# High and low parts of the attention outputs made per token tile, and the output product waiting for its own half

## The chip, the cores and the metric

The kernel runs on one core of one Trainium2 chip. The metric is the device time of one execution in microseconds (us); the number quoted for a kernel is the median of several runs. A core has engines that run their own instruction streams side by side and wait for one another by semaphores: TensorE (PE in the profile, its weight loads PEld), VectorE (DVE), ScalarE (ACT), GpSimd (POOL) and SyncE (SP), which here issues all the DMAs.

## The reference, cut to what matters

Four sequences of 2048 tokens with 512 features pass through one pre-norm block. The attention is between the 16 heads of one token (not between tokens), and the feed-forward part has 64 groups of 16 hidden units.

```python
x = x + attn(layernorm(x))      # q = x@Wq, latent = x@Wdown, kv = latent@Wup, rope on q and k
                                # att = softmax(q_h . k_g / sqrt(32)) over the heads g of the same token
                                # out = (att @ v).reshape(B, T, 512) @ Wout + bout
x = x + ffn(layernorm(x))       # s = x@Win, h = relu(s*W1 + b1), g = sum_h h*W2 + b2, g@Wout + bout
```

The step that the change touches is `out @ Wout`. The kernel computes such products in three passes on 32-bit data rounded for TensorE: it splits each operand into a high part (the rounded value) and a low part (what the rounding left), and adds high x high, high x low and low x high.

## The kernel before, in words

The 8192 tokens are cut into 32 blocks of 256 tokens, and each block into two tiles of 128 (`TILES` = 2, index `t`). The work on a block is staged over several steps of a software pipeline of 35 steps. Step `s` does the scores' softmax and the head outputs of block s-1, the latent, q, k and v products of block s, the output product of block s-2, the feed-forward part of block s-3, and prepares block s+1 and s+2. The steps 6 to 29 run in a hardware loop, two steps unrolled; the others are written out; the last two output stages stand in `tail`. Every engine has its own order by hand inside a step, which is what sets the order of the work:

- TensorE in step s: scores (L946), latent (L960), transposes of the second norm (L922), q product tile 0 (L977), feed-forward input (L988), q product tile 1, the k and v products (L1016: first k, then v), `out_product` tile 0 and tile 1 (L1031, 12 matmuls each), hidden sums (L1002), transposes of the first norm (L922), head outputs (L1044), feed-forward output (L1058).
- ScalarE: ..., the biased feed-forward input (L633), the first four of eight `relus` (L601), `outputs_hi` (L555), the last four `relus`, the first norm of the next block (L562), two sums of squares and sums, `g_high` (L642), ...
- GpSimd: first norm factors, `normalise` of the probabilities (L453), `outputs_lo` (L461), the bias adds of k and q (L419), a mean, the bias add of v, the second norm's factors (L408 to L413), two residual adds (L470, L478).
- VectorE: ..., turns of k, q tile 1, v rows and v (L738, L766), `add_x1` with the residual add (L822) and the norm statistics (L825) of each tile, `g_low` (L811), ...
- SyncE: `o_heads` (four DMAs that bring the head outputs back from DRAM with features on the partitions), the next `x`, the diagonal copies `p_diag` and `k_diag`, then the stores.

The data of the change: `o_heads` is [128, q, c, t, d] in SBUF, 1024 values a partition, for both tiles. `outputs_hi` copies it, rounded and with its dimensions reordered, into `oT[HI]` [128, c, t, q, j] (semaphore `oT_hi`, one increment a block). `outputs_lo` waits for that, subtracts it from `o_heads` and writes `oT[LO]` (semaphore `oT_split`, one increment a block). `out_product(b, t)` waits for `oT_split` of the block, and its 12 matmuls use `oT[HI][:, c, t]` and `oT[LO][:, c, t]`, that is tile t alone. `outputs_hi` of the next block waits for `y_done` of both tiles, so a buffer isn't written while TensorE still reads it.

Of the kernel before, what the change touches and what calls it, by code (L numbers as in the profile page):

```python
# [33 lines left out]
F32 = mybir.dt.float32  # L34
F32R = mybir.dt.float32r
ALU = mybir.AluOpType
# [4 lines left out]
TILES = 2  # L41
# [20 lines left out]
def preln_block(nc, x, Wq, bq, Wdown, bdown, Wup, bup, Wout, bout,  # L62
# [11 lines left out]
    with ExitStack() as ctx:  # L74
        def sb(name, shape, dt=F32):
            return ctx.enter_context(nc.sbuf_tensor(name, shape, dt))

        def sem(name):
            return ctx.enter_context(nc.semaphore(name))
# [54 lines left out]
        o_heads = sb("o_heads", [P, QUAD, KC, TILES, DH])  # L134
        oT = [sb(f"oT_{n}", [P, KC, TILES, QUAD, DH], F32R) for n in ("hi", "lo")]
# [87 lines left out]
        oT_hi = sem("oT_hi")  # L223
        oT_split = sem("oT_split")
# [24 lines left out]
        HI, LO = 0, 1  # L249
        PASSES = ((HI, HI), (HI, LO), (LO, HI))  # L250

        def by_quadrant(turned):

            return turned[:, :, :, :, :].rearrange("p c t q j -> p q (c t) j")

        def live(b):

            return not isinstance(b, int) or 0 <= b < BLOCKS
# [5 lines left out]
        def wait_block(eng, signal, per_block, b):  # L264

            if not isinstance(b, int):
                eng.wait_ge(signal, b * per_block + per_block)
            elif b >= 0:
                eng.wait_ge(signal, (min(b, BLOCKS - 1) + 1) * per_block)

        def wait_bank(pe, *users):


            for signal, per_block, b in users:
                if live(b):
                    wait_block(pe, signal, per_block, b)
                    return
# [23 lines left out]
        def _(sp):  # L301
            def step(s, par):

                if live(s - 2):
                    wait_block(sp, o_moved, 16, s - 2)
                    wait_block(sp, oT_split, 1, s - 3)
                    for head in range(QUAD):
                        sp.dma_start(o_heads[DH * head:DH * head + DH].rearrange("p q c t d -> p q (c t d)"),
                                     o_dram.rearrange("(q d) (h n) -> h d q n", q=QUAD, h=QUAD)[head]).then_inc(o_in, 16)

                if live(s + 2):
                    wait_block(sp, xn_ready, TILES, s)
                    sp.dma_start(x_tok[par][:, :, :], x_blocks[s + 2]).then_inc(x_in[par], 16)

                if live(s - 1):
                    wait_block(sp, x1_ready, TILES, s - 3)
                    sp.dma_start(x_res[1 - par][:, :, :], x_blocks[s - 1]).then_inc(xres_in[1 - par], 16)


                if live(s - 1):  # L320
                    wait_block(sp, p_turned, TILES, s - 1)
                    for c in range(C):
                        for odd in range(2):
                            rows = slice(32 * c + H * odd, 32 * c + H * odd + H)
                            sp.dma_start(p_diag[rows, c, odd].rearrange("p t q r h -> p (t q r h)"),
                                         pT[rows, odd].rearrange("p t q r h -> p (t q r h)")).then_inc(pdiag_in, 16)

                if live(s):
                    wait_block(sp, k_ready, 1, s)
                    for quad in range(QUAD):  # L330
                        rows = slice(DH * quad, DH * quad + DH)
                        sp.dma_start(k_diag[rows, quad % ROW_TILES].rearrange("p t j g -> p (t j g)"),
                                     k_col[rows].rearrange("p t j g -> p (t j g)")).then_inc(kdiag_in, 16)

                if live(s - 1):
                    wait_block(sp, o_evacuated, TILES, s - 1)
                    wait_block(sp, o_in, 16 * QUAD, s - 2)
                    sp.dma_start(o_dram, o_quad[:, :, :, :, :].rearrange("p q c t d -> p (q c t d)")).then_inc(o_moved, 16)

                if live(s - 3):  # L340
                    wait_block(sp, out_summed, TILES, s - 3)
                    sp.dma_start(out_blocks[s - 3], out_tok[1 - par][:, :, :]).then_inc(stored[1 - par], 16)
# [29 lines left out]

            sp.wait_ge(diag_zeroed, 2)
            run_steps(sp, lambda: step(0, 0), step)
            for b in range(2):
                sp.wait_ge(stored[b], 16 * (BLOCKS // 2))
# [16 lines left out]
        def _(pool):  # L393
# [63 lines left out]
            def outputs_lo(b):  # L457

                wait_block(pool, o_in, 16 * QUAD, b)
                wait_block(pool, oT_hi, 1, b)  # L460
                nc.gpsimd.tensor_tensor(by_quadrant(oT[LO]), o_heads[:, :, :, :, :].rearrange("p q c t d -> p q (c t) d"),  # L461
                                        by_quadrant(oT[HI]).bitcast(F32), ALU.subtract).then_inc(oT_split, 1)

            def ln2(b):
                rstd(b, ln2_var, mean_var2, ln2_eps, rstd2, ln2_rstd, shift2, ln2_shift)
# [25 lines left out]
            def step(s, par):  # L491
                if live(s + 1):
                    ln1_factors(s + 1)
                if live(s - 1):
                    normalise(s - 1)
                if live(s - 2):
                    outputs_lo(s - 2)
                if live(s):
                    add_bias(s, k_turned, k_col, bk_col, k_ready)
                    add_bias(s, q_turned, q_col, bq_col, q_ready)  # L500
                if live(s + 2):
                    ln1_center(s + 2)
                if live(s):
                    add_v_bias(s)
                if live(s - 2):
                    ln2(s - 2)
                if at(s, 1):
                    pool.wait_ge(tables_in, 16 * TABLE_DMAS)
                    w2_diagonals()
                if live(s - 1):  # L510
                    x_plus_bout(s - 1, 1 - par)
                if live(s - 2):
                    x1_plus_bout2(s - 2, par)

            def tail(e, f):

                outputs_lo(f)
                ln2(f)
                x1_plus_bout2(f, f % 2)
# [8 lines left out]
        def _(act):  # L528
# [22 lines left out]
            def outputs_hi(b):  # L551

                wait_block(act, o_in, 16 * QUAD, b)
                wait_block(act, y_done, TILES, b - 1)
                nc.scalar.copy(by_quadrant(oT[HI]),  # L555
                               o_heads[:, :, :, :, :].rearrange("p q c t d -> p q (c t) d")).then_inc(oT_hi, 1)

            def ln_apply(b, src, rstd_sb, shift, shift_ready, dst, ready):

# [97 lines left out]
            def step(s, par):  # L657
# [19 lines left out]
                if live(s - 2):  # L677
                    outputs_hi(s - 2)
# [15 lines left out]
            def tail(e, f):  # L694

                ln2_apply(e, e % 2)
                outputs_hi(f)
                copy_hi(e, x2T_done, x2T[HI], x2T_hi, BANK_OT)
                ffn_input_biased(e)
                relus(e, 0)  # L700
                relus(e, 1)
                ln2_apply(f, f % 2)
                copy_hi(f, x2T_done, x2T[HI], x2T_hi, BANK_OT)
                g_high(e)
                ffn_input_biased(f)
                relus(f, 0)
                relus(f, 1)
                g_high(f)
# [200 lines left out]
        def _(pe):  # L909
            def wait_half(signal, b, i):  # L910
                pe.wait_ge(signal, b * 2 + (i + 1))

            def weights(b, count):

                if isinstance(b, int) and b == 0:
                    pe.wait_ge(weights_lo, count)
# [104 lines left out]
            def out_product(b, t, *bank_users):  # L1021

                weights(b, W_O)
                wait_block(pe, oT_split, 1, b)
                if live(b + 2):
                    wait_half(q_turned, b + 2, t)
                else:
                    wait_bank(pe, *bank_users)
                for n, (a, w) in enumerate(PASSES):
                    for c in range(KC):  # L1030
                        last = nc.tensor.matmul(ps[:, BANK_S + t, :], oT[a][:, c, t].rearrange("p q j -> p (q j)"), wo[w][:, c, :],  # L1031
                                                start=(n + c == 0), stop=(n == 2 and c == KC - 1))
                last.then_inc(y_done, 1)
# [109 lines left out]
```

## Time and profile before

| | us |
|---|---|
| median of 3 runs (lowest, highest) | 907.27 (906.16, 907.96) |
| the profiled execution: its own time | 903.74 |
| the profiled execution: span from first to last instruction | 902.0 |

| engine | busy us | share of the span | instructions |
|---|---|---|---|
| PE (matmuls) | 825.0 | 91% | 10496 |
| PEld (weight loads, beside the matmuls) | 687.0 | 76% | 10496 |
| DVE | 675.4 | 75% | 1006 |
| ACT | 550.6 | 61% | 1129 |
| POOL | 615.3 | 68% | 559 |

A profile's line names the engine, the line of the kernel, the operation, the tiles written and read, and the shape. Idle time stands in square brackets with the instruction that ended it (the releaser). Matmuls overlap, so the time from one start to the next tells more than their durations. All times within a trace count from the first instruction of the span.

### The profile page before, as it was taken

To read this page: it belongs to the slowest core of one execution; us is meant where nothing else is said; L and a number is where in the kernel's file an instruction comes from. 1 tells how busy PE (TensorE), PEld (TensorE's weight loads), DVE (VectorE), ACT (ScalarE), POOL (GpSimd) and SP (SyncE) were. 2 spreads that over 40 slices of the span, in tenths; PEclk is the share of its full clock that TensorE was granted. 3 is DMA by queue.
4 is the path that set the end of the run, shared out by engine and by line. 5 is a ranking of instruction groups with operands and counts; after the bars stand their busy time and mean duration, and the time that the engine had idled before them with its cause. 6 is when DMAs were issued, how large, how long until landed. Compare 5 with 4: busy or idle time off the path is not lost.

```text
span 902.0 us, 26360 instructions
## 1 busy us (share of the span) xinstructions
PE 825.0 (91%) x10496; PEld 687.0 (76%) x10496; DVE 675.4 (75%) x1006; ACT 550.6 (61%) x1129; POOL 615.3 (68%) x559
## 2 busy tenths in 40 slices
PE   4879999999999999999999999999999999998645
PEld 3768887787888778888888788888778788877534
DVE  4698787788878778887777788778778887877412
ACT  5646566656755666676566657755665676554333
POOL 3588778667667776766777677667766766767330
PEclk9989999999999999999999999999999999999877
DMA  8344443344344334444433344444334444443111
GB/s 241 109 129 133 141 125 116 107 153 149 130 143 146 101 105 132 151 130 143 145 116 115 107 151 143 134 143 134 107 102 144 151 128 144 125 115 105 62 60 48
DMA packets 59173, 114.21 MB, mean 127 GB/s; under 512 B 16000, under 2 KB 32896, under 8 KB 59136
## 3 DMA queue, kind: packets, MB, share of 16 engines
q1 hardware_dynamic: 59136, 113.70, 41.2%
q8 instruction: 26, 0.43, 0.2%
q14 instruction: 11, 0.09, 0.0%
HBM read 54.93 MB, written 33.55 MB: 98 GB/s over the span
## 4 chain that ended last, share of the span: by engine, by line
PE 56%; POOL 17%; issue 13%; ACT 8%; DVE 3%; DMA 1%; POOLq 0%; ACTq 0%; SPq 0%; DVEq 0%
PE ps L1031 21%; POOL oT_lo L461 8%; PE ps L977 7%; PE ps L1002 7%; PE ps L922 4%; PE ps L1044 4%; ACT h_ffn L601 4%; PE ps L960 4%; PE ps L988 3%; POOL x1b L478 3%; PE ps L946 3%; PE ps L1058 2%; ACT oT_hi L555 2%; POOL prob L453 2%; POOL rstd L445 1%
## 5 line engine op out<-in xcount | busy, mean ns | idle before, releaser
L642 ACT ACTIVATE g_parts<-ps,b_col 64x128 fp32r<-64x128 f32 x64 | 23.3, 363 | 188.1 <-PE ps L1002 187.3
L601 ACT ACTIVATE h_ffn<-s_ffn,b_col,w_col 128x256 f32<-128x256 f32 x256 | 132.8, 591 | 2.9
L453 POOL TENSOR_TENSOR prob<-prob,p_rsum 128x512 f32<-128x512 f32 x64 | 66.8, 1064 | 85.9 <-DVE p_rsum L795 85.9
L461 POOL TENSOR_TENSOR oT_lo<-o_heads,oT_hi 128x1024 fp32r<-128x1024 f32 x32 | 76.8, 2400 | 59.3 <-ACT oT_hi L555 59.3
L1031 PE MATMUL ps<-wo_hi,oT_hi 128*128 128x512 f32 x256 | 74.2, 412 | 36.7 <-POOL oT_lo L461 36.7
L1031 PEld LDWEIGHTS ps<-wo_hi,oT_hi 128*128 128x128 f32 x256 | 46.6, 192 | 58.0 <-issue 29.7
L419 POOL TENSOR_TENSOR k_col<-k_col,bk_col 128x1024 f32<-128x1024 f32 x32 | 77.3, 2415 | 15.6 <-DVE k_col L738 15.6
L822 DVE TENSOR_TENSOR x<-ps,x_res 128x512 f32<-128x512 f32 x64 | 44.3, 691 | 54.5 <-PE ps L1031 54.5
L738 DVE STREAM_TRANSPOSE k_col<-ps 128x512 f32<-128x512 f32 x64 | 64.3, 1080 | 24.9 <-PE ps L1016 24.8
L419 POOL TENSOR_TENSOR q_col<-q_col,bq_col 128x1024 f32<-128x1024 f32 x32 | 77.3, 2414 | 1.3 <-DVE q_col L738 1.3
L419 POOL TENSOR_TENSOR v_col<-v_col,bv_col 128x1024 f32<-128x1024 f32 x32 | 77.3, 2417 | 0.0
L470 POOL TENSOR_TENSOR x_res<-x_res,bo_row 128x1024 f32<-128x1024 f32 x32 | 76.7, 2398 | 0.0
L478 POOL TENSOR_TENSOR x1b<-x,bo_row 128x1024 f32<-128x1024 f32 x32 | 76.2, 2382 | 0.0
L977 PE MATMUL ps<-wq_hi,xT_hi 128*128 128x512 f32 x256 | 72.2, 404 | 0.0
L1031 PE MATMUL ps<-wo_lo,oT_hi 128*128 128x512 f32 x256 | 70.7, 399 | 0.0
L1031 PE MATMUL ps<-wo_hi,oT_lo 128*128 128x512 f32 x256 | 70.2, 396 | 0.0
L977 PE MATMUL ps<-wq_hi,xT_lo 128*128 128x512 f32 x256 | 69.2, 392 | 0.0
L1002 PEld LDWEIGHTS ps<-h_ffn,w_diag 128*64 128x64 f32 x1024 | 56.8, 139 | 16.0 <-issue 10.9
L977 PE MATMUL ps<-wq_lo,xT_hi 128*128 128x512 f32 x256 | 68.8, 391 | 0.0
L1002 PE MATMUL ps<-h_ffn,w_diag 128*64 128x128 f32 x1024 | 64.9, 280 | 4.1 <-ACT h_ffn L601 2.7
L738 DVE STREAM_TRANSPOSE q_col<-ps 128x512 f32<-128x512 f32 x64 | 66.1, 1032 | 3.2 <-PE ps L977 3.1
L1044 PE MATMUL ps<-p_diag,v_rows 128*32 128x128 f32 x2048 | 64.0, 278 | 3.1 <-DMA p_diag<-pT 3.1
(115 smaller groups left out, 2123.1 us busy)
## 6 DMA issues: line engine op xcount, KB each, us to landing
x_tok<-in_L_attn_x_dram SPq DMA_DIRECT2D x32, 512.0 KB, 4.1
k_diag<-k_col SPq DMA_DIRECT2D x128, 128.0 KB, 2.4
x_res<-in_L_attn_x_dram SPq DMA_DIRECT2D x32, 512.0 KB, 4.8
o_dram<-o_quad SPq DMA_DIRECT2D x32, 512.0 KB, 2.7
o_heads<-o_dram SPq DMA_DIRECT2D x128, 128.0 KB, 3.0
out_dram<-out_tok SPq DMA_DIRECT2D x32, 512.0 KB, 3.4
p_diag<-pT SPq DMA_DIRECT2D x256, 32.0 KB, 1.9
h_ffn<-in_L_attn_Wq_dram SPq DMA_DIRECT2D x1, 1024.0 KB, 9.3
```

What stands on the lines that cost most here:

```text
L419: nc.gpsimd.tensor_tensor(v, v, bias_col[:, :].unsqueeze(1).to_broadcast([P, TILES * 32, H]), ALU.add).then_inc(ready, 1)
L453: nc.gpsimd.tensor_tensor(prob[:, t], prob[:, t], p_rsum[:, t, :].unsqueeze(2).to_broadcast([P, QUAD * R, H]), ALU.mult).then_inc(p_ready, 1)
L461: nc.gpsimd.tensor_tensor(by_quadrant(oT[LO]), o_heads[:, :, :, :, :].rearrange("p q c t d -> p q (c t) d"), by_quadrant(oT[HI]).bitcast(F ...
L470: nc.gpsimd.tensor_tensor(x_res[par][:, :, :], x_res[par][:, :, :], bo_row[:, :].unsqueeze(1).to_broadcast([P, TILES, D]), ALU.add).then_i ...
L478: nc.gpsimd.tensor_tensor(x1b[par][:, :, :], x1[:, :, :], bo2_row[:, :].unsqueeze(1).to_broadcast([P, TILES, D]), ALU.add).then_inc(x1b_re ...
L601: last = nc.scalar.activation(h_ffn[:, n, :], s_ffn[:, :], ACT.Relu, bias=b1_col[:, n:n + 1], scale=w1_col[:, n:n + 1])
L738: nc.vector.transpose(col[:, t].rearrange("p j h -> p h j"), ps[:, bank + t, :].rearrange("p (h d) -> p h d", d=DH)).then_inc(turned, 1)
L822: nc.vector.tensor_tensor(x1[:, t, :], ps[:, BANK_S + t, :], x_res[par][:, t, :], ALU.add).then_inc(x1_ready, 1)
L977: last = nc.tensor.matmul(ps[:, BANK_S + t, :], xT[a][:, c, tok], wq[w][:, c, :], start=(n + c == 0), stop=(n == 2 and c == KC - 1))
L1002: last = nc.tensor.matmul(ps[M * t:M * t + M, BANK_OT + t, 0:P], w2_diag[:, n, :], h_ffn[:, n, P * t:P * t + P], start=(n == 0), stop=(n = ...
L1031: last = nc.tensor.matmul(ps[:, BANK_S + t, :], oT[a][:, c, t].rearrange("p q j -> p (q j)"), wo[w][:, c, :], start=(n + c == 0), stop=(n ...
L1044: last = nc.tensor.matmul(ps[rows, BANK_O + t, :].rearrange("p (c r o h) -> p c r o h", c=C, o=2, h=H)[:, :, pair], v_rows[:, t, quad, pai ...
```

## The change

`outputs_hi` and `outputs_lo` become loops over the two token tiles: each tile's half of `o_heads` (512 values a partition) has an instruction of its own, with a semaphore increment of its own. GpSimd's half t waits for ScalarE's half t. `out_product(b, t)` waits for the count of its own half, where it waited for the whole block. SyncE's wait before the next `o_heads` DMAs counts two increments a block. The reordering of dimensions stays; the access pattern is that of one tile.

```diff
-        def by_quadrant(turned):
+        def of_tile(turned, t):
 
-            return turned[:, :, :, :, :].rearrange("p c t q j -> p q (c t) j")
+            return turned[:, :, t].rearrange("p c q j -> p q c j")
...
-                    wait_block(sp, oT_split, 1, s - 3)
+                    wait_block(sp, oT_split, TILES, s - 3)
...
             def outputs_lo(b):
 
                 wait_block(pool, o_in, 16 * QUAD, b)
-                wait_block(pool, oT_hi, 1, b)
-                nc.gpsimd.tensor_tensor(by_quadrant(oT[LO]), o_heads[:, :, :, :, :].rearrange("p q c t d -> p q (c t) d"),
-                                        by_quadrant(oT[HI]).bitcast(F32), ALU.subtract).then_inc(oT_split, 1)
+                for t in range(TILES):
+                    pool.wait_ge(oT_hi, b * 2 + (t + 1))
+                    nc.gpsimd.tensor_tensor(of_tile(oT[LO], t), o_heads[:, :, :, t, :], of_tile(oT[HI], t).bitcast(F32),
+                                            ALU.subtract).then_inc(oT_split, 1)
...
-                nc.scalar.copy(by_quadrant(oT[HI]),
-                               o_heads[:, :, :, :, :].rearrange("p q c t d -> p q (c t) d")).then_inc(oT_hi, 1)
+                for t in range(TILES):
+                    nc.scalar.copy(of_tile(oT[HI], t), o_heads[:, :, :, t, :]).then_inc(oT_hi, 1)
...
             def out_product(b, t, *bank_users):
 
                 weights(b, W_O)
-                wait_block(pe, oT_split, 1, b)
+                wait_half(oT_split, b, t)
```

## Rows read from the trace of the kernel before

**Rows 1.** Waits by engine and line: total us, times, longest
```profile
PE ps L1031 <- POOL oT_lo L461: 36.7, 31, 7.4
```

**Rows 2.** Timeline of one steady step, the output path: start, duration, engine, line
```profile
398.63 1.03 ACT L555 CAST oT_hi<-o_heads 128x1024 fp32r<-128x1024 f32 x1
399.80 2.41 POOL L461 TENSOR_TENSOR oT_lo<-o_heads,oT_hi 128x1024 fp32r<-128x1024 f32 x1 [1.87 <-ACT oT_hi L555]
401.14 0.40 PE L1016 MATMUL ps<-wv_hi,lat_v_lo 128*128 128x512 f32 x1
402.34 1.19 PE L1031 MATMUL ps<-wo_hi,oT_hi 128*128 128x512 f32 x4 [0.80 <-POOL oT_lo L461]
403.36 1.08 PE L1031 MATMUL ps<-wo_lo,oT_hi 128*128 128x512 f32 x4
405.20 1.07 PE L1031 MATMUL ps<-wo_hi,oT_hi 128*128 128x512 f32 x4
```

**Rows 3.** Timeline of TensorE, first and last of 29 regular waits
```profile
88.55 0.40 PE L1016 MATMUL ps<-wv_hi,lat_v_lo 128*128 128x512 f32 x1
89.66 1.21 PE L1031 MATMUL ps<-wo_hi,oT_hi 128*128 128x512 f32 x4 [0.72 <-POOL oT_lo L461]
...
819.25 1.21 PE L1031 MATMUL ps<-wo_hi,oT_hi 128*128 128x512 f32 x4 [0.72 <-POOL oT_lo L461]
```

**Rows 4.** Timeline of TensorE in step 2, v product into output product
```profile
66.75 0.39 PE L1016 MATMUL ps<-wv_hi,lat_v_lo 128*128 128x512 f32 x1
66.98 1.07 PE L1031 MATMUL ps<-wo_hi,oT_hi 128*128 128x512 f32 x4
67.90 1.08 PE L1031 MATMUL ps<-wo_lo,oT_hi 128*128 128x512 f32 x4
```

**Rows 5.** Groups by line and shape, whole span: busy us, mean ns
```profile
L587 ACT CAST w2o_hi<-out_tok 128x512 fp32r<-128x512 f32 x1 | 0.6, 620 | 0.0
L453 POOL TENSOR_TENSOR prob<-prob,p_rsum 128x512 f32<-128x512 f32 x64 | 66.8, 1064 | 85.9 <-DVE p_rsum L795 85.9
L429 POOL TENSOR_TENSOR w_diag<-fold,w_col 128x512 f32<-128x512 f32 x1 | 1.4, 1372 | 0.1
```

**Rows 6.** Timeline of the same steady step, the neighbours of the output path
```profile
401.55 1.51 ACT L562 ACTIVATE xn<-x_tok,shift,rstd 128x512 f32<-128x512 f32 x2
406.22 0.70 DVE L825 BATCH_NORM_STATS2 stats<-x 128x6 f32<-128x512 f32 x1
408.04 1.97 PE L1002 MATMUL ps<-h_ffn,w_diag 128*64 128x128 f32 x32
408.15 0.69 DVE L822 TENSOR_TENSOR x<-ps,x_res 128x512 f32<-128x512 f32 x1 [1.23 <-PE ps L1031]
409.94 1.09 PE L922 MATMUL ps<-ident,xn 128*128 128x128 f32 x8
410.49 0.74 DVE L811 SCALAR_TENSOR_TENSOR g_parts<-ps,b_col,g_parts 64x128 fp32r<-64x128 f32 x2 [0.93 <-ACT g_parts L642]
411.60 0.20 POOL L408 TENSOR_TENSOR rstd<-mean_var,eps 128x2 f32<-128x2 f32 x1 [2.17 <-DVE mean_var L833]
```

**Rows 7.** Timeline of the last two output products
```profile
839.80 1.03 ACT L555 CAST oT_hi<-o_heads 128x1024 fp32r<-128x1024 f32 x1
843.38 2.08 PE L1031 MATMUL ps<-wo_hi,oT_hi 128*128 128x512 f32 x4 [6.16 <-POOL oT_lo L461]
848.10 1.08 PE L1031 MATMUL ps<-wo_hi,oT_hi 128*128 128x512 f32 x4
866.10 2.07 PE L1031 MATMUL ps<-wo_hi,oT_hi 128*128 128x512 f32 x4 [7.45 <-POOL oT_lo L461]
871.35 0.64 PE L988 MATMUL ps<-x2T_hi,wi_hi 128*128 128x256 f32 x4
```

**Rows 8.** Windows: busy time (instructions) of PE, PEld, DVE, ACT, POOL; granted clock
```profile
400.00:500.00 100.00, 96.76 (x1294) 80.71 (x1293) 79.90 (x122) 63.77 (x134) 73.37 (x66) 1.00 0.43 128
850.00:875.00 25.00, 15.90 (x147) 12.84 (x146) 6.30 (x12) 7.35 (x13) 8.20 (x7) 0.80 0.18 64
```

## The prediction

> **What bounds the kernel now.** I read the engines' shares first, in the table above: the matmuls are busy for 91% of the span and no other engine for more than 75%, so the question is what TensorE waits for. The view of waits answers: its largest wait by far is L1031, the output product, for GpSimd's `oT_lo`, 36.7 us in 31 waits [rows 1]. The timeline shows what kind of waits they are. 29 are alike, one in each step from 3 to 31: 0.80 or 0.82 us in the 24 steps of the hardware loop, 0.72 or 0.73 in the five steps around it, of which the first and the last stand in [rows 3]. The other two are the last two output products, 6.16 and 7.45 us [rows 7], and 29 x 0.8 + 13.6 gives the 36.7. Everywhere else in a steady step TensorE runs from one product into the next; over 100 us it is busy for 96.76 at a granted clock of 1.00, its 2.4 GHz level [rows 8].
>
> The busy-based gap understates the loss, since the end of a matmul is modelled. Step 2 shows the same transition without a wait: the last v matmul starts at 66.75, the first of the output product at 66.98, that is 0.23 later, and the first four take 0.92 [rows 4]. In a steady step TensorE could so have started at 401.14 + 0.23 = 401.37; it started at 402.34, 0.97 later, and its first four matmuls took 1.02, 0.10 more than without a stop [rows 2]. A steady step loses 0.97 + 0.10 = 1.07 us. In the five other steps the start is 89.66 - (88.55 + 0.23) = 0.88 late [rows 3], so 0.98 in all.
>
> What holds it is one path: ScalarE's copy from 398.63 for 1.03, GpSimd's subtraction from 399.80 for 2.41, then 0.13 to the matmul [rows 2]. GpSimd had been idle for 1.87 and starts 0.14 after the copy.
>
> **The change part by part.** *The pieces.* No row shows a half of either operation, so I take the nearest. ScalarE's rounding copy of 128x512 from SBUF takes 0.62 [rows 5]; half of the whole would be 0.52. I take 0.62, since it is the same operation at that size. GpSimd's two-operand operations on 128x512 take 1.06 (probabilities) and 1.37 (the diagonals) [rows 5]; half of the 2.41 is 1.20. I take 1.20 because it comes from the same operation and lies between the two, and keep 1.06 and 1.37 as ends.
>
> *Tile 0.* ScalarE is done at 398.63 + 0.62 = 399.25, GpSimd starts at 399.39, ends at 400.59 (400.45 to 400.76), and TensorE may start at 400.72, at worst 400.89. It only arrives there at 401.37. The wait is covered with 0.65 to spare, 0.48 at the worst end, so the whole 1.07 goes, the 0.10 of restarting included (if that stays, 0.97).
>
> *Tile 1.* ScalarE's second half is done by 399.87, before GpSimd gets to it; GpSimd ends by 401.8, at worst 402.13. TensorE needs it after the 12 matmuls of tile 0, 401.37 + 12 x 0.23 = 404.1. The added wait in front of it costs nothing, and what is queued behind it on TensorE (hidden sums, transposes) isn't held.
>
> *The price on ScalarE.* Two pieces are 2 x 0.62 - 1.03 = 0.21 dearer at most. Behind them are four `relus` and the norm of the next block, which starts at 401.55 [rows 6]. With 0.21 on it the norm ends at 403.27; the transposes that read it start at 409.94 [rows 6], 1.07 earlier after the change: 5.6 to spare. The hidden sums, from 408.04, have as much. So I cost it at nothing; without that cover it would be 0.21 a step, 6 us.
>
> The Trainium skill (Perfetto Trace Analysis, Optimizing Scalar/DVE Operations) speaks against such a split: it gives every ScalarE instruction on SBUF a fixed overhead of about 93 ns and advises grouping where the engine is saturated. By that figure the second instruction would add an estimated 0.09 us a block, and were ScalarE the bound, some 3 us over 32 blocks. The trace has it busy for 63.77 of 100 us [rows 8], so the condition isn't met here.
>
> *GpSimd.* It works 2.12 to 2.74 us in place of 2.41 but starts 0.41 earlier, so the bias adds of k, q and v behind it come 0.08 to 0.7 earlier. It next waits for the norm statistics, 2.17 at 411.60 [rows 6]; those come 1.07 earlier, and over 1 us of that idle time is left. SyncE's wait only counts otherwise: its low parts are a step old.
>
> *What is late next.* TensorE's work from the hidden sums to the v product keeps its distances, as its inputs hang on its own earlier results. Only work begun before the closed gap and needed after it gets less room. The closest is VectorE: it ends the statistics of tile 0 at 406.92 and waits 1.23 for the second output product [rows 6]. After the change 0.16 of that is left, and behind it 0.93 before `g_low` [rows 6]. About 1.1 us a step would have to be lost there before TensorE saw it. So TensorE itself sets the step, which from the first to the last of 29 is (819.25 - 89.66) / 28 = 26.06 now [rows 3], and 26.06 - 1.07 = 25.0 after.
>
> *The last two blocks.* Here TensorE has nothing to do meanwhile and the path is bare: copy at 839.80, product at 843.38, 3.58 us [rows 7]; the second one runs the same path. With pieces it is 0.62 + 0.14 + 1.20 + 0.13 = 2.09, so 1.49 less, twice, and both lie on the chain that ends last: 3.0. The clock makes that uncertain. After idling for 6.16 and 7.45 us TensorE runs this product slowly: 843.38 to 848.10 is 4.72, 866.10 to 871.35 is 5.25, for work of 12 x 0.23 = 2.75 [rows 7], in a stretch with a granted clock of 0.80, so partly at 1.2 GHz [rows 8]. If the clock rises at the same moment as now, an earlier start gives half: 1.5 in all. If it doesn't fall, a further 1.97 + 2.5 = 4.5 is gained. I take 3.0, the rise moving with the start.
>
> *The sum.* 24 x 1.07 + 5 x 0.98 + 3.0 = 25.7 + 4.9 + 3.0 = 33.6. The profiled execution took 903.74, so 870.1 by its own measure. It lies 3.5 below the median of the runs, which I leave as an offset: 907.27 - 33.6 = 873.7. The ends of its terms: 29 x 0.1 less if the restart stays and 1.5 less at the end give 878; 4.5 more gives 869.
>
> **The rivals.** *The clock stays up at the end.* TensorE idles 1.5 us less before each of the last two products. If that keeps the 2.4 GHz, the time is 873.7 - 4.5 = 869. Against it: about 4.7 and 6 us of idling are left. The Trainium skill (TensorE: Matmul & The Clock Gate, Part 1) describes that clock as one that falls with idling and that activity releases, which fits the slow products above; what it would make of idling that is a quarter shorter comes to the same 869.
>
> *A piece on GpSimd costs as much as the whole* (its time set by something other than the number of elements). Then tile 0 is ready only by ScalarE's 0.41 earlier: 29 x 0.41 + 2 x 0.41 = 12.7, 894 us. Against it: the two pieces' neighbours and the whole go with their size within a third [rows 2, 5]. If ScalarE's piece cost the whole too, tile 0 would be ready when it is now: no change, 907.
>
> *VectorE becomes the bound.* It has 1.1 us a step, as said. If half of the gap came back there, the time would be 907.27 - 33.6/2 = 890. For it: it is busy for 79.90 of 100 us, which would become 83 in the shorter step. Against it: most of its idle time is waiting for TensorE.
>
> *Slower: the pieces are so dear that tile 1 comes late.* Both read and write runs of 32 values now, where the whole read a contiguous row. TensorE asks for tile 1 at 405.20 now; GpSimd has from 399.39 for two pieces, so from (405.20 - 0.13 - 399.39) / 2 = 2.84 us a piece the step gets longer than now. At 3.2 it is 29 x 0.72 = 21, that is 928. Against it: no row of that size is above 1.37.
>
> **How the numbers follow.** The forecast as summed 0.81, the clock staying up 0.06, VectorE or a dearer GpSimd piece 0.07, no change 0.03, slower 0.03. The predicted time is that of the first, 874. The range holds the first two, with their ends at 869 and 878 and about 1 us for the scatter of the runs: 868 to 879, 0.87 of the chances. About 0.2% is what a measurement can tell from no change here; faster by more than that is the first three cases, 0.94.
>
> **What would show it.** Right: the wait of L1031 for L461 is gone in the steady steps, and the first four matmuls of the output product take 0.92; the step is 25.0 us from one `oT_lo` to that of the next; GpSimd's pieces take 1.06 to 1.37 and ScalarE's about 0.6; VectorE's wait before the second residual add falls to some 0.2. Wrong: a new wait of TensorE, at the second output product (tile 1 late), at the transposes or the hidden sums (ScalarE late) or at the feed-forward output (VectorE late), or a granted clock under 1.00 in the steady part now that TensorE doesn't pause.

## The result and the profile after

The changed kernel takes 872.32 us (median of 4 runs, 871.36 to 872.81) where the kernel before took 907.16 beside it: a ratio of 0.9615, 95% interval 0.9598 to 0.9632. The forecast was 874 us in a range of 868 to 879. The profiled execution took 871.36 and has a span of 869.6, 32.4 less than before.

In the changed file the lines behind the edit have moved by one: the output product is L1032, its transposes L923, the hidden sums L1003; the low part is L462, the high part L557. The view of waits, in us in total, times and longest:

```profile
PE ps L1032 <- POOL oT_lo L462: 11.0, 2, 6.4
POOL oT_lo L462 <- ACT oT_hi L557: 46.7, 31, 3.2
DVE x L823 <- PE ps L1032: 22.7, 34, 6.2
POOL rstd L408 <- DVE mean_var L834: 60.1, 31, 10.6
```

The first line answers to [rows 1]: of 31 waits for the low part, the two near the end are left. A steady step's output path, in the timeline, answers to [rows 2] and [rows 6]:

```profile
385.90 1.13 ACT L557 CAST oT_hi<-o_heads 128x512 fp32r<-128x512 f32 x2
386.59 2.56 POOL L462 TENSOR_TENSOR oT_lo<-o_heads,oT_hi 128x512 fp32r<-128x512 f32 x2 [1.38 <-ACT oT_hi L557]
...
388.40 0.39 PE L1017 MATMUL ps<-wv_hi,lat_v_lo 128*128 128x512 f32 x1
...
388.63 1.07 PE L1032 MATMUL ps<-wo_hi,oT_hi 128*128 128x512 f32 x4
...
389.55 1.08 PE L1032 MATMUL ps<-wo_lo,oT_hi 128*128 128x512 f32 x4
...
394.33 0.69 DVE L823 TENSOR_TENSOR x<-ps,x_res 128x512 f32<-128x512 f32 x1 [0.25 <-PE ps L1032]
...
397.78 0.20 POOL L408 TENSOR_TENSOR rstd<-mean_var,eps 128x2 f32<-128x2 f32 x1 [1.41 <-DVE mean_var L834]
```

The output product follows the last v matmul 0.23 later and its first four matmuls take 0.92, as in the step that never waited [rows 4]. GpSimd's pieces take 1.30 each (median of 64, 1.26 to 1.31), ScalarE's 0.61 (0.60 to 0.63). The first low piece is done at 386.59 + 1.30 = 387.89, TensorE could start 0.13 later, at 388.02, and arrives at 388.63: 0.61 to spare.

The timeline of TensorE shows the first and the last of the same 29 steps:

```profile
88.59 1.07 PE L1032 MATMUL ps<-wo_hi,oT_hi 128*128 128x512 f32 x4
...
788.37 1.07 PE L1032 MATMUL ps<-wo_hi,oT_hi 128*128 128x512 f32 x4
```

A step is (788.37 - 88.59) / 28 = 24.99 us, where it was 26.06. The windows (busy time of PE, PEld, DVE, ACT, POOL, then the granted clock) answer to [rows 8]:

```profile
400.00:500.00 100.00, 100.00 (x1313) 84.56 (x1312) 82.58 (x125) 68.23 (x146) 76.33 (x73) 1.00 0.45 136
800.00:825.00 25.00, 16.45 (x178) 13.10 (x166) 13.17 (x22) 11.11 (x22) 10.33 (x11) 0.80 0.28 94
```

TensorE is busy all the time, still at the full clock, and on the chain that ended last it now holds 91% of the span, where it held 56% and GpSimd 17% before:

```profile
PE 91%; DVE 3%; ACT 2%; POOL 1%; DMA 1%; issue 0%; SPq 0%; DVEq 0%; ACTq 0%; POOLq 0%
```

### The profile page after: what moved, and what is told of

Read it like the earlier page. It is cut to its first block, busy times and chain, and to the rows that moved or that the text cites. A ratio compares the mean times of both kernels' runs of the same rounds, so it can differ in the third digit from the quotient of the medians.

```text
span 869.6 us, 26412 instructions
## 1 busy us (share of the span) xinstructions
PE 817.8 (94%) x10496; PEld 689.3 (79%) x10496; DVE 673.8 (77%) x1006; ACT 555.0 (64%) x1161; POOL 619.9 (71%) x591
## 4 chain that ended last, share of the span: by engine, by line
PE 91%; DVE 3%; ACT 2%; POOL 1%; DMA 1%; issue 0%; SPq 0%; DVEq 0%; ACTq 0%; POOLq 0%
PE ps L1032 21%; PE ps L978 20%; PE ps L1017 10%; PE ps L1003 7%; PE ps L923 7%; PE ps L1045 7%; PE ps L989 6%; PE ps L961 5%; PE ps L947 5%; PE ps L1059 4%; ACT h_ffn L602 1%; DMA o_heads<-o_dram 0%; DMA x_tok<-in_L_attn_x_dram 0%; DVE wo_lo L747 0%; ACT x_unread L578 0%
## 5 line engine op out<-in xcount | busy, mean ns | idle before, releaser
L462 POOL TENSOR_TENSOR oT_lo<-o_heads,oT_hi 128x512 fp32r<-128x512 f32 x64 | 81.7, 1298 | 46.7 <-ACT oT_hi L557 46.7
L1032 PE MATMUL ps<-wo_hi,oT_hi 128*128 128x512 f32 x256 | 71.0, 400 | 11.0 <-POOL oT_lo L462 11.0
L1032 PE MATMUL ps<-wo_lo,oT_hi 128*128 128x512 f32 x256 | 70.6, 399 | 0.0
L1032 PE MATMUL ps<-wo_hi,oT_lo 128*128 128x512 f32 x256 | 70.1, 396 | 0.0
L1003 PEld LDWEIGHTS ps<-h_ffn,w_diag 128*64 128x64 f32 x1024 | 56.8, 140 | 16.0 <-issue 10.9
L1003 PE MATMUL ps<-h_ffn,w_diag 128*64 128x128 f32 x1024 | 64.9, 280 | 4.1 <-ACT h_ffn L602 2.7
L534 ACT CAST x2T_hi<-ps 128x512 fp32r<-128x512 f32 x64 | 34.5, 590 | 49.8 <-PE ps L923 49.8
L1032 PEld LDWEIGHTS ps<-wo_hi,oT_hi 128*128 128x128 f32 x256 | 48.8, 192 | 22.0 <-POOL oT_lo L462 11.6
```

The lines of the kernel that those rows point to most:

```text
L462: nc.gpsimd.tensor_tensor(of_tile(oT[LO], t), o_heads[:, :, :, t, :], of_tile(oT[HI], t).bitcast(F32), ALU.subtract).then_inc(oT_split, 1)
L1003: last = nc.tensor.matmul(ps[M * t:M * t + M, BANK_OT + t, 0:P], w2_diag[:, n, :], h_ffn[:, n, P * t:P * t + P], start=(n == 0), stop=(n = ...
```

## The experiments

The theory: a steady step loses what the low part of tile 0 comes later than TensorE's own arrival, plus 0.10 to restart, and nothing else in the change matters there. The rivals: the pieces as such bring the gain, both engines' pieces are needed, another engine becomes the bound, and, for the end, that the clock has little to do with what is missing there. All kernels start from the changed one. Each ratio is to the kernel before, measured on the same chip: 905.61 us for the first three kernels and for the one with a pass left out, 905.16 for the two with a late GpSimd and the first with added matmuls, 905.71 for the second with added matmuls. The steps are counted as above, from the first to the last of the 29 output products.

**GpSimd's pieces alone.** ScalarE makes the high part whole again (`by_quadrant` is the helper of the kernel before).

```diff
-                for t in range(TILES):
-                    nc.scalar.copy(of_tile(oT[HI], t), o_heads[:, :, :, t, :]).then_inc(oT_hi, 1)
+                nc.scalar.copy(by_quadrant(oT[HI]),
+                               o_heads[:, :, :, :, :].rearrange("p q c t d -> p q (c t) d")).then_inc(oT_hi, TILES)
```

> GpSimd makes the low part in two pieces, each waiting for the whole high part; ScalarE copies the high part whole, as before the change; the output product waits per tile. In the trace of the changed kernel ScalarE starts at 385.90; whole (1.03) and 0.14 later, GpSimd would start at 387.07, end its first piece (1.30) at 388.37, and TensorE may start at 388.50; it arrives at 388.63. Theory (only the moment at which tile 0 is ready counts, against TensorE's own arrival): still no wait in the steady steps, 0.13 to spare, and about 0.5 us later in each of the last two blocks: 873 us. Rival (ScalarE's pieces are needed, TensorE wants the signal well ahead to run on without a stop): 0.1 to 0.3 a step come back, 876 to 881 us.

Measured: 872.94 us (871.78 to 874.11), ratio 0.9645 [0.9626, 0.9665]. Its timeline:

```profile
386.12 1.03 ACT L560 CAST oT_hi<-o_heads 128x1024 fp32r<-128x1024 f32 x1
387.23 2.54 POOL L466 TENSOR_TENSOR oT_lo<-o_heads,oT_hi 128x512 fp32r<-128x512 f32 x2 [1.80 <-ACT oT_hi L560]
388.63 0.40 PE L1021 MATMUL ps<-wv_hi,lat_v_lo 128*128 128x512 f32 x1
388.86 1.10 PE L1036 MATMUL ps<-wo_hi,oT_hi 128*128 128x512 f32 x4
389.80 1.07 PE L1036 MATMUL ps<-wo_lo,oT_hi 128*128 128x512 f32 x4
```

By the 1.30 of a piece, tile 0 is ready at 387.23 + 1.30 + 0.13 = 388.66, 0.2 before TensorE arrives, and the product follows the v matmul without a gap. The step is 25.00, that of the changed kernel 24.99. ScalarE's half of the change isn't needed in the steady steps; only the margin is smaller. The rival of a signal needed well ahead falls.

**ScalarE's pieces alone.** GpSimd waits for both high pieces and makes the low part whole.

```diff
-                for t in range(TILES):
-                    pool.wait_ge(oT_hi, b * 2 + (t + 1))
-                    nc.gpsimd.tensor_tensor(of_tile(oT[LO], t), o_heads[:, :, :, t, :], of_tile(oT[HI], t).bitcast(F32),
-                                            ALU.subtract).then_inc(oT_split, 1)
+                wait_block(pool, oT_hi, TILES, b)
+                nc.gpsimd.tensor_tensor(by_quadrant(oT[LO]), o_heads[:, :, :, :, :].rearrange("p q c t d -> p q (c t) d"),
+                                        by_quadrant(oT[HI]).bitcast(F32), ALU.subtract).then_inc(oT_split, TILES)
```

> ScalarE copies the high part in two pieces, GpSimd waits for both and makes the low part whole; the output product waits for that. Theory: the second piece makes GpSimd's start 0.1 later than before the change, and nothing is gained: 0.1 x 31 = 3 us slower than the kernel before, 910 us. Rival (a good part of the gain is ScalarE's shorter pieces): 0.4 a step faster than before, 895 us.

Measured: 909.15 us (10 runs, 906.61 to 912.43) against 905.61 before on the same chip, ratio 1.0044 [1.0027, 1.0061]. In a steady step of its trace the two pieces take 1.12 and GpSimd starts 1.27 after the first of them, 0.10 later than before the change; the step is 26.19 against 26.06. The split of a copy whose reader takes both halves costs 0.1 a step, as forecast, and brings nothing.

**Pieces, but tile 0 waits for both.**

```diff
-                wait_half(oT_split, b, t)
+                wait_block(pe, oT_split, TILES, b)
```

> The pieces stay, the output product of tile 0 waits for both low halves. Theory: the second piece ends at 386.59 + 2.56 = 389.15 in the trace of the changed kernel, TensorE could start at 389.28 and arrives at 388.63, so it waits 0.65 and restarts for 0.10: 29 x 0.75 = 22 and about 1.3 in each of the last two blocks, 872.3 + 24.4 = 897 us. Rival (the pieces themselves, that start 0.4 earlier, bring most of the gain and the wait per tile little): 873 to 880 us.

Measured: 896.89 us (895.27 to 898.11), ratio 0.991 [0.9891, 0.9929]. The wait is back in the steady steps, smaller than before:

```profile
395.25 2.54 POOL L462 TENSOR_TENSOR oT_lo<-o_heads,oT_hi 128x512 fp32r<-128x512 f32 x2 [1.38 <-ACT oT_hi L557]
...
397.08 0.40 PE L1017 MATMUL ps<-wv_hi,lat_v_lo 128*128 128x512 f32 x1
397.93 1.19 PE L1032 MATMUL ps<-wo_hi,oT_hi 128*128 128x512 f32 x4 [0.45 <-POOL oT_lo L462]
398.95 1.08 PE L1032 MATMUL ps<-wo_lo,oT_hi 128*128 128x512 f32 x4
```

The start is 397.93 - (397.08 + 0.23) = 0.62 late, 0.13 after GpSimd's last piece, and the first four matmuls take 1.02 again. Of some 35 us that the change brings, about 25 hang on the one line of the wait. The pieces without it are 8.7 us faster than the kernel before: the step is 25.77, 0.29 shorter, about the 0.41 by which ScalarE's shorter first piece lets GpSimd start earlier, less the 0.13 that GpSimd's two pieces take longer than the whole (2.54 for 2.41).

**GpSimd made late on purpose.** A subtraction on scratch data goes between GpSimd's wait for tile 0 and its first piece, of 256 and of 512 columns.

```diff
                 for t in range(TILES):
                     pool.wait_ge(oT_hi, b * 2 + (t + 1))
+                    if t == 0:
+                        nc.gpsimd.tensor_tensor(idle_out[:, :], idle_in[:, :], idle_in[:, :], ALU.subtract)
```

> The changed kernel with a 128x256 subtraction on scratch data put on GpSimd between its wait for the high part of tile 0 and its first piece, in every block. By size it takes about 0.65 us. In the changed kernel the first piece is done 0.61 before TensorE arrives. Theory (that spare time is free, and past it a late tile costs its lateness and a restart of 0.10): 0.04 late, between 0 and 0.14 a step, 872 to 877 us, with 1.3 of it in the last two blocks. Rival (GpSimd's work is itself on the path): 0.65 x 31 = 20 us more, 892 us.

> The same with 128x512, about 1.30 us. Theory: 0.69 late and a restart of 0.10, 29 x 0.79 = 23, and 2.6 in the last two blocks: 898 us. Rival (GpSimd's work is itself on the path): 1.30 x 31 = 40 us more, 912 us. Rival (GpSimd's lateness reaches TensorE by another way, the biases of k, q and v behind it or the norm's factors): a wait elsewhere and more than 898.

Measured: 874.51 us (873.74 to 877.57) and 889.36 us (888.19 to 890.4); ratios 0.9671 [0.9644, 0.9697] and 0.9825 [0.9801, 0.9848]. First 256, then 512 columns:

```profile
386.74 0.61 POOL L467 TENSOR_TENSOR idle_out<-idle_in 128x256 f32<-128x256 f32 x1 [1.37 <-ACT oT_hi L565]
387.31 2.55 POOL L468 TENSOR_TENSOR oT_lo<-o_heads,oT_hi 128x512 fp32r<-128x512 f32 x2
...
388.57 0.40 PE L1025 MATMUL ps<-wv_hi,lat_v_lo 128*128 128x512 f32 x1
388.81 1.11 PE L1040 MATMUL ps<-wo_hi,oT_hi 128*128 128x512 f32 x4
```

```profile
392.75 1.04 POOL L467 TENSOR_TENSOR idle_out<-idle_in 128x512 f32<-128x512 f32 x1 [1.37 <-ACT oT_hi L565]
393.75 2.55 POOL L468 TENSOR_TENSOR oT_lo<-o_heads,oT_hi 128x512 fp32r<-128x512 f32 x2
...
394.58 0.40 PE L1025 MATMUL ps<-wv_hi,lat_v_lo 128*128 128x512 f32 x1
395.17 1.20 PE L1040 MATMUL ps<-wo_hi,oT_hi 128*128 128x512 f32 x4 [0.20 <-POOL oT_lo L468]
396.20 1.08 PE L1040 MATMUL ps<-wo_lo,oT_hi 128*128 128x512 f32 x4
```

The small one moves the first low piece by 0.57 (386.74 to 387.31), nearly all of the 0.61 to spare. The output product still follows the v matmul 0.24 later, but its first four matmuls take 0.97 (median of the 29) in place of 0.92, and the step is 25.08 against 24.99: 29 x 0.09 = 2.6. The kernel takes 2.2 us more than the 872.32 of the result and 3.8 more than the 870.69 that the changed kernel took on the same chip.

The large one took 1.04, not the 1.30 that I had put in, so the forecast of 898 was too high and its mechanism right: TensorE starts 395.17 - (394.58 + 0.23) = 0.36 late and restarts for 0.11. The step is 25.52, 0.53 longer, 0.06 more than these two explain. 29 x 0.53 = 15.4, with 2 x 1.0 at the end 17.4, of the 889.36 - 870.69 = 18.7 measured. In the steady steps TensorE waits for nothing but the low part, so the biases behind GpSimd's pieces hold nothing up at 1.0 us late.

**What bounds the step now.** This kernel leaves out one of the output product's three passes, high x low.

```diff
-                for n, (a, w) in enumerate(PASSES):
+                for n, (a, w) in enumerate(PASSES[::2]):
...
-                                                start=(n + c == 0), stop=(n == 2 and c == KC - 1))
+                                                start=(n + c == 0), stop=(n == 1 and c == KC - 1))
```

> Leaves out one of the three passes of the output product, high x low (8 of 24 matmuls a step); the rest as in the changed kernel. Theory (TensorE alone sets the step now): 8 x 0.229 = 1.83 a step and block, 32 x 1.83 = 58.6, so 814 us. VectorE's wait before the second residual add is 0.25 in the changed kernel, and behind it stand 0.93 and the 1.6 that its second result is early for the feed-forward output; it becomes late but not so late that TensorE waits. Rival (VectorE is the next bound): only 0.25 a step comes off, 864 us, or 0.25 + 0.93, 838 us.

Measured: 815.65 us (813.33 to 817.15), ratio 0.9 [0.8977, 0.9022]: 56.7 less than the 872.32 of the changed kernel, for 58.6 of matmuls. The step is 23.19, 1.80 shorter for 1.83 of matmuls. TensorE alone sets it; VectorE isn't the next bound even 1.8 us a step further on, though there its wait for the residual add is gone from the steady steps (4 waits are left of 34), and with it the one before `g_low`:

```profile
DVE x L823 <- PE ps L1032: 10.8, 4, 5.3
```

**The end of the kernel.** In its profile the changed kernel gained less there than forecast. Two kernels fill TensorE's waits with matmuls on unused data, which write a free bank (the filled kernels). In the first there are 10 ahead of a feed-forward input near the end and 18 and 25 ahead of the last two output products. The expectation calls that input the last but one; two more follow it. The edit shows the helper and one of the three places:

```diff
+            def keep_busy(count):
+
+                for n in range(count):
+                    nc.tensor.matmul(ps[:, BANK_O, :], wq[HI][:, 0, 0:P], wq[HI][:, 0, :], start=True, stop=True)
...
+                if at(s, BLOCKS):
+                    keep_busy(18)
                 if live(s - 2):
                     out_product(s - 2, 0, (s_centered, TILES, s - 1))
...
```

> The changed kernel with 10, 18 and 25 matmuls on unused data put into TensorE's long waits near the end (before the last but one feed-forward input, and before the last two output products); they write a free bank that nothing reads. Theory (the last two blocks gained 1.5 us less than forecast because the clock was at 1.2 GHz in those stretches): the products of the two blocks take 2.75 each in place of 4.50 and 5.29 and the feed-forward input 0.85 less, 5.1 in all: 867 us. Rival (the clock isn't what costs there, or the added matmuls run slowly themselves and come in the way): no change or slower, 872 to 876 us.

> The changed kernel as it is, beside the other runs on the same chip: 872 us.

Measured: 867.29 us (866.64 to 868.65), ratio 0.9581 [0.9563, 0.9599], beside 870.69 for the changed kernel, 0.962 [0.9599, 0.9641]. The changed kernel's last two products, then those with the added matmuls:

```profile
811.69 2.07 PE L1032 MATMUL ps<-wo_hi,oT_hi 128*128 128x512 f32 x4 [4.65 <-POOL oT_lo L462]
...
816.19 1.10 PE L1032 MATMUL ps<-wo_hi,oT_hi 128*128 128x512 f32 x4
...
833.19 2.08 PE L1032 MATMUL ps<-wo_hi,oT_hi 128*128 128x512 f32 x4 [6.39 <-POOL oT_lo L462]
...
838.48 0.93 PE L989 MATMUL ps<-x2T_hi,wi_hi 128*128 128x256 f32 x4
```

```profile
813.03 1.19 PE L1037 MATMUL ps<-wo_hi,oT_hi 128*128 128x512 f32 x4 [0.56 <-POOL oT_lo L462]
...
815.89 1.08 PE L1037 MATMUL ps<-wo_hi,oT_hi 128*128 128x512 f32 x4
...
826.61 7.16 PE L1025 MATMUL ps<-wq_hi 128*128 128x512 f32 x25
...
831.28 2.55 POOL L462 TENSOR_TENSOR oT_lo<-o_heads,oT_hi 128x512 fp32r<-128x512 f32 x2 [2.98 <-ACT oT_hi L557]
833.61 1.08 PE L1037 MATMUL ps<-wo_hi,oT_hi 128*128 128x512 f32 x4
...
836.36 0.66 PE L989 MATMUL ps<-x2T_hi,wi_hi 128*128 128x256 f32 x4
```

Tile 0 of the two products takes 4.50 and 5.29 without and 2.86 and 2.75 with the added work. The 25 took 7.16 in place of 25 x 0.23 = 5.75: they ran partly at the low clock (0.82 granted on average), ended late, and the product behind them started at 833.61 where its low part was done at 831.28 + 1.30 = 832.58. So 0.9 of the 5.1 was lost again. By the medians the gain is 3.4; the 0.8 that is still missing isn't traced, and single executions of one kernel differ by more than that at the end (a table below).

The second kernel keeps the 10 and the 18 and fills the waits of the tail as well, from the moment that TensorE runs out of work:

```diff
+                wait_block(pe, o_evacuated, TILES, f)
+                keep_busy(6)
                 x2T_transposes(e, e % 2, (out_summed, TILES, e - 1))
+                keep_busy(24)
                 out_product(f, 0, (x1_ready, TILES, e))
...
+                keep_busy(19)
                 x2T_transposes(f, f % 2, (x2T_split, 2, e))
+                keep_busy(5)
                 hidden_sums(e, (x2T_split, 2, f))
...
+                keep_busy(6)
                 hidden_sums(f, (out_summed, TILES, e))
```

> As the run with 10, 18 and 25 added matmuls, with 6, 24, 19, 5 and 6 in the tail in place of the 25: ahead of both last transposes, of the last output product and of both last hidden sums, each a little shorter than the wait that it fills. Theory (1.2 GHz is what those stretches cost): the added matmuls run fast and no longer come 0.9 in the way, the last transposes take 1.0 in place of 1.97, the last but one hidden sums 1.97 in place of 3.68 and their feed-forward input 0.3 less: 3.8 off the 867.3, so 863.5 us. Rival (the clock falls all the same, since one waiting stretch is left before each): 867 us or more.

> The changed kernel as it is, on the same chip as the run with matmuls kept going to the end: 870 to 873 us.

Measured: 863.54 us (862.6 to 865.74), ratio 0.9539 [0.9516, 0.9563], beside 871.12 for the changed kernel, 0.9618 [0.9597, 0.9639]. The windows of the end show the clock:

```profile
800.00:825.00 25.00, 23.56 (x311) 18.72 (x309) 14.45 (x24) 13.14 (x24) 12.99 (x13) 1.00 0.34 117
825.00:850.00 25.00, 23.51 (x142) 19.36 (x143) 6.23 (x12) 9.96 (x19) 9.11 (x9) 1.00 0.13 43
```

It stays at 1.00 where the changed kernel had 0.80 from 800 to 825 and 0.71 from 825 to 850. The last transposes and the last but one hidden sums take half of what they take in the changed kernel (1.97 and 3.68):

```profile
844.21 1.09 PE L923 MATMUL ps<-ident,out_tok 128*128 128x128 f32 x8 [0.57 <-ACT out_tok L563]
...
846.86 1.97 PE L1003 MATMUL ps<-h_ffn,w_diag 128*64 128x128 f32 x32 [0.41 <-DVE x2T_lo L731]
```

Of the kernels here that compute the whole reference this is the fastest, 7.6 us below the changed one.

## Why the prediction was right, and where it was off

*What bounds the kernel.* Right: the 29 equal waits were the loss, and the busy-based 0.8 understated it. The step lost 26.06 - 24.99 = 1.07, the 0.97 + 0.10 of the prediction. From the first to the last of the 29, the time went from 729.59 to 699.78, 29.8 less over 28 steps, where 28 of the predicted steps give 29.6.

*The pieces.* ScalarE's was sized right (0.61 for 0.62). GpSimd's was taken at 1.20 and is 1.30, inside the ends of 1.06 and 1.37; nothing hangs on it, as 0.61 of spare time is left for the 0.65 forecast. The late kernels showed that the price begins where this spare time ends.

*Tile 1, ScalarE, GpSimd behind the pieces.* Right: no new wait of TensorE anywhere in the steady steps. GpSimd's wait for the norm statistics went from 2.17 to 1.41, with over 1 forecast. ScalarE's two pieces together take 1.13 for 1.03, and that 0.10 is paid only in the kernel where GpSimd waits for both. The Trainium skill's overhead for one more ScalarE instruction on SBUF, about 93 ns (Perfetto Trace Analysis, Optimizing Scalar/DVE Operations), agrees with the 0.10. The prediction took that section of the Trainium skill to speak against the split, which reads it too narrowly: its advice to group is for a saturated engine, and for engines that aren't saturated and cause idle time on others it says that breaking up instructions may let work be done sooner. The trace has ScalarE busy for 68.23 of 100 us; the pieces that were needed in the steady steps are GpSimd's.

*What is late next.* Right: VectorE's wait before the second residual add fell to 0.25, forecast 0.16, and TensorE sets the step. The room behind it was put too small: about 1.1 us a step were to bring VectorE in TensorE's way, and with 1.8 a step taken off, TensorE still doesn't wait for it. The rival that VectorE becomes the bound fell twice, here and with a pass left out.

*The last two blocks.* The weak step is the term "I take 3.0, the rise moving with the start". The two profiled spans differ by 32.4. By the last steady product 819.25 - 788.37 = 30.9 of it were there, so the end brought 1.5. What held is the path: after ScalarE's copy both products start 1.5 earlier (809.63 to 811.69 is 2.06 for 3.58 [rows 7], 831.12 to 833.19 is 2.07 for 3.59). Two things were left out.

One is that the copy of the last block comes later. It waits for the head outputs on their way through DRAM, first in the kernel before, then in the changed one:

```profile
862.51 1.04 ACT L555 CAST oT_hi<-o_heads 128x1024 fp32r<-128x1024 f32 x1 [5.00 <-DMA o_heads<-o_dram]
```

```profile
831.12 1.14 ACT L557 CAST oT_hi<-o_heads 128x512 fp32r<-128x512 f32 x2 [5.46 <-DMA o_heads<-o_dram]
```

From the last copy of head outputs out of PSUM it is 862.51 - 854.85 = 7.66 before and 831.12 - 823.00 = 8.12 after; the two other traces of the changed kernel have 7.99 and 8.00. So 0.3 to 0.5 of the second 1.5 is lost there. Why is not shown.

The other is the clock. I had only asked when it would rise in the product, not whether it would fall elsewhere. In the profiled execution of the changed kernel it falls one piece of work sooner than in the kernel before, in the feed-forward input behind the steady steps:

```profile
804.49 0.84 PE L989 MATMUL ps<-x2T_hi,wi_hi 128*128 128x256 f32 x4 [2.81 <-DVE x2T_lo L731]
...
807.08 0.47 ACT L634 ACTIVATE s_ffn<-ps,bi_col 128x256 f32<-128x256 f32 x1 [3.17 <-PE ps L989]
```

That is 2.59 to its bias, at a granted clock of 0.60; in the kernel before, the same work took 1.74 at 1.00, after a wait of the same length (2.82). But the place isn't fixed by the kernel. The changed kernel was profiled twice more, beside the two filled ones. Their traces show the same work as follows, in the second one at full speed again:

```profile
805.26 1.22 PE L989 MATMUL ps<-x2T_hi,wi_hi 128*128 128x256 f32 x4 [2.82 <-DVE x2T_lo L731]
...
808.23 0.47 ACT L634 ACTIVATE s_ffn<-ps,bi_col 128x256 f32<-128x256 f32 x1 [3.55 <-PE ps L989]
```

```profile
805.96 0.74 PE L989 MATMUL ps<-x2T_hi,wi_hi 128*128 128x256 f32 x4 [2.74 <-DVE x2T_lo L731]
...
807.69 0.47 ACT L634 ACTIVATE s_ffn<-ps,bi_col 128x256 f32<-128x256 f32 x1 [2.32 <-PE ps L989]
```

| us | feed-forward input to its bias (granted clock) | tile 0 of the last but one product | tile 0 of the last product | from the last steady product to the end |
|---|---|---|---|---|
| kernel before | 1.74 (1.00) | 4.72 | 5.25 | 82.75 |
| changed, the profile above | 2.59 (0.60) | 4.50 | 5.29 | 81.23 |
| changed, beside the first filled kernel | 2.97 (0.50) | 5.20 | 4.48 | 81.78 |
| changed, beside the second | 1.73 (1.00) | 5.29 | 4.61 | 79.49 |

Against the one trace of the kernel before, three executions of the same changed kernel so gain 1.5, 1.0 and 3.3 at the end. What failed is the assumption that the rise of the clock simply moves with the start: where the clock falls and rises differs from one execution to the next, and the three ends lie up to 2.3 us apart. Whether the change brings 3.0 there on average stays open; the medians measured side by side gain 34.8, 34.5 and 34.6, about 1 more than the sum of 33.6. That the low clock costs time at the end is shown by the two filled kernels, in which the input takes 1.73 and 1.74 and tile 0 of the two products 2.75 to 2.87. The rival in which the clock stays up on its own didn't come about; its 4.5 is there to be had by filling the waits.

*The offset.* The profiled execution was forecast at 870.1 and took 871.36, 1.3 more. The median was forecast 3.5 above it and lies 1.0 above. The two errors cancel, so that the median came within 1.4 us of the 873.7 is in part luck; the 30 us of the steady steps are not.

## What to carry to other kernels

When the bounding engine waits for a whole that it uses in parts, what counts is when its first part is ready against its own arrival: work that out from starts of matmuls, add the restart, and the gain of a step is there to a tenth of a us; beyond that margin earlier pieces bring nothing, and a piece whose reader takes both costs. Splitting the producer does little without the reader's wait for its own part. Where an engine has run out of work near the end, forecast its clock for every piece of work on the chain there, not only for the one that the change moves, and read more than one trace before a difference of 1 or 2 us there is given a cause.

## What the runs showed of the hardware that was not expected

The granted clock near the end differed between executions of the same kernel: after waits of 2.81, 2.82 and 2.74 the same feed-forward input ran at a mean granted clock of 0.60, 0.50 and 1.00 (1.00 is the 2.4 GHz level, 0.50 the 1.2 GHz level) in three executions of the changed kernel. Filling the waits with unused matmuls kept 1.00 through to 850 us and was worth 871.12 - 863.54 = 7.6 us at the end of the kernel, just under 1%. On GpSimd a subtraction of 128x512 took 1.04 with the same contiguous tile as both inputs and 1.30 with two tiles read and written in runs of 32.
